# A transformer tower on eight cores: zero products in the last experts' opening, data waits for five barriers, and more products round the quantised layer

**Profiler page.** One profiled execution on the slowest core, in us unless ns is written; L12 is line 12 of the kernel. 1 busy time (PEld: TensorE's weight loads), 2 busy tenths in 40 slices (PEclk: granted clock), 3 DMA queues, 4 the chain that ended last, 5 costly groups with the idle time before them and its releaser, 6 DMA issues.

```text
span 623.8 us, 9037 instructions; the slowest of 8 cores (614.1 to 623.8 us)
## 1 busy us (share of the span) xinstructions
PE 522.1 (84%) x3271; PEld 407.6 (65%) x3271; DVE 442.1 (71%) x809; ACT 334.3 (54%) x697; POOL 122.6 (20%) x151
## 2 busy tenths in 40 slices
PE   3736589277989999999686688997999999999996
PEld 2313277134659999756465444995578757699996
DVE  2377965655777998747699966676666348699874
ACT  1566664435456776467466511654344374676760
POOL 0000000021420000127277722001363134000000
PEclk9955699678999999995667798999999999988888
DMA  8999999899500444400000000695000000025000
GB/s 265 335 347 338 342 343 339 317 323 337 173 2 11 176 171 178 176 1 1 1 0 1 1 0 1 188 323 198 1 3 2 2 1 1 1 88 179 1 1 15
DMA packets 9421, 80.80 MB, mean 130 GB/s; under 512 B 1281, under 2 KB 1826, under 8 KB 2466
## 3 DMA queue, kind: packets, MB, share of 16 engines
q1 hardware_dynamic: 9378, 80.23, 38.0%
HBM read 80.00 MB, written 0.23 MB: 129 GB/s over the span
## 4 chain that ended last, share of the span: by engine, by line
PE 58%; DVE 22%; DMA 5%; ACT 4%; issue 4%; POOL 3%; DVEq 1%; PEldq 1%; ACTq 0%; SPq 0%; POOLq 0%; PEld 0%
PE bank L1670 11%; PE bank L1617 10%; PE bank L311 5%; DMA slot<-in_wte 4%; PE bank L1297 3%; DVE wte_parts L491 3%; DVE arena L2613 3%; PE bank L734 2%; PE bank L1937 2%; PE bank L1933 1%; PE bank L1948 1%; PE bank L376 1%; PE bank L419 1%; PE bank L1285 1%; PE bank L700 1%
## 5 line engine op out<-in xcount | busy, mean ns | idle before, releaser
L311 PE MATMUL bank<-resident 128*128 128x512 bf16 (+1 forms) x306 | 82.1, 403 | 26.8 <-POOL rounded L2240 10.6
L1670 PE MATMUL bank<-split_mem 128*128 128x304 f32 x480 | 78.1, 315 | 2.2 <-DVE split_mem L1786 1.2
L1617 PE MATMUL bank<-split_mem 128*128 128x304 f32 x480 | 77.9, 313 | 0.0
L1670 PEld LDWEIGHTS bank<-split_mem 128*128 128x128 f32 x480 | 72.8, 203 | 4.0 <-issue 2.3
L1617 PEld LDWEIGHTS bank<-split_mem 128*128 128x128 f32 x480 | 72.4, 200 | 1.1 <-issue 1.0
L311 PEld LDWEIGHTS bank<-resident 128*128 128x128 bf16 x306 | 29.7, 104 | 63.8 <-issue 20.3
L463 ACT ACTIVATE slot<-slot 128x896 f32<-128x896 f32 x45 | 42.1, 938 | 12.8 <-DMA slot<-in_wte 12.7
L1786 DVE TENSOR_TENSOR split_mem<-wide,split_mem 128x608 fp32r<-128x608 f32 x48 | 37.9, 790 | 12.2 <-ACT split_mem L1712 11.6
L491 DVE TENSOR_REDUCE wte_parts<-slot 128x3 f32<-128x2688 f32 x12 | 35.3, 2950 | 14.9 <-DMA slot<-in_wte 14.9
L2254 POOL TENSOR_TENSOR arena<-arena 128x608 f32<-128x608 f32 x24 | 35.7, 1487 | 25.1 <-DVE arena L2601 15.8
L2613 DVE TENSOR_TENSOR_SCAN arena<-arena,bank 128x304 f32<-128x304 f32 x48 | 35.0, 771 | 4.5 <-ACT arena L2491 2.3
(11 more groups left out here) (391 smaller groups left out, 1156.8 us busy)
## 6 DMA issues: line engine op xcount, KB each, us to landing
slot<-in_wte SPq DMA_DIRECT2D x27, 1344.0 KB, 16.5
slot<-in_experts SPq DMA_DIRECT2D x24, 1344.0 KB, 7.8
late<-in_late SPq DMA_DIRECT2D x1, 3360.0 KB, 26.3
late<-in_wo SPq DMA_DIRECT2D x1, 1728.0 KB, 16.2
slot<-in_wte SPq DMA_DIRECT2D x3, 448.0 KB, 9.6
rest<-in_rest SPq DMA_DIRECT2D x1, 1281.0 KB, 12.2
arena<-in_patches SPq DMA_DIRECT2D x1, 912.0 KB
arena<-in_w_emb SPq DMA_DIRECT2D x1, 576.0 KB
```

The costliest lines, as they stand in the source:

```text
L311: nc.tensor.matmul(bank[:, b, first:], constants[:, 0:P], constants[:, first:], start=True, stop=True)
L1617: last = nc.tensor.matmul(bank[:, n % 4, 0:TOKENS], r32(w), r32(x), start=(i == 0), stop=(i == len(pairs) - 1))
L1670: last = nc.tensor.matmul(bank[:, y, 0:TOKENS], r32(w2[:, f, own:own + P]), r32(x), start=(e == 0 and f == 0 and i in (0, 3)), stop=(e == ...
```

**Old kernel.**

- time, median of 3 runs: 622.35 us (620.69, 622.35, 635.69)
- the profiled execution's own time: 625.62 us
- span of the profile (slowest core, 0): 623.8 us
- spans of cores 0 to 7, us: 623.8, 623.3, 614.1, 617.5, 615.1, 621.0, 616.1, 616.8
- mean granted TensorE clock of cores 0 to 7: 0.878, 0.888, 0.913, 0.911, 0.913, 0.896, 0.916, 0.910
- busy share of TensorE, VectorE, ScalarE, GpSimd: 84%, 71%, 54%, 20%
- granted clock in 148 to 152 us, cores 1 to 7: 1.00, 1.00, 0.60, 0.82, 0.80, 1.00, 1.00
- granted clock in 560 to 580 us, cores 1 to 6: 0.81, 1.00, 1.00, 1.00, 1.00, 1.00

**Task.**

```python
h = tokens(x)                                       # 38 tokens of 192 features for each image
h = h + L0_attn(layernorm(h))                       # also needs the mean of a 50257 x 192 table
h = h + L0_ffn(layernorm(h))                        # quantised:
    # x_int8 = clip(round(x / 0.02), -128, 127)
    # out = (x_int8 @ weight_int8) * (0.02 * 0.01) + bias
h = h + L1_attn(layernorm(h))                       # 12 heads, rotary, causal
h = h + L1_ffn(layernorm(h))                        # 8 experts, top 2, gelu
h = h + L2_attn(layernorm(h))                       # state space scan
h = h + L2_ffn(layernorm(h))                        # 8 experts with a capacity
h = h + L3_attn(layernorm(h))
h = h + L3_ffn(layernorm(h)):                       # attention of its own, then
    # for e in range(8):
    #     he = gelu(t @ w1[e].T + b1[e]);  ye = he @ w2[e].T + b2[e];  out += cw[:, e] * ye
```

**Modification.** Five barriers (behind the normalisations 3, 4, 5, 7 and 10) become `follow`: VectorE, ScalarE and TensorE wait for the last part of the turned input and for GpSimd's signal, without draining or waiting for each other, and GpSimd only signals. In the second dense experts' stage (`q` is 1) a product of 512 zero-like columns into bank 5 is issued after every second feature tile of the opening and of the first two experts, six in all. In the quantised layer the bias is added to `h` as soon as the normalised tiles have been made, no longer after the quantising; `warm` issues six products instead of five before the layer's own and four behind them. The normalisation behind it issues 11 instead of 8 before its transposes and two behind them.

```diff
+FIRST_REST = 1
...
                     for f in range(OPENED):
                         part(0, f, (2, 3, 4)).then_inc(h_sum.sem, 1)
+                        if q and f % 2:
+                            warm(FIRST_REST, 5)
...
                         part(e, f, range(5)).then_inc(h_sum.sem, 1)
+                        if q and e < 2 and f % 2:
+                            warm(FIRST_REST, 5)
...
         def quant_dve(dve, ch):
+            dve.wait_ge(cnt("normed_ready").sem, cnt("normed_ready", TURNS[2] * TILES).done(TILES - 1))
+            for t in range(TILES):
+                ch.step(nc.vector.tensor_tensor(tile_h(h, t), tile_h(h, t), const("bias_int8")[0:ROWS[t]], ALU.add))
             for j in range(TPAIRS):
                 ...
                 nc.vector.tensor_scalar(quantised[:, :, own], xT[:, :, own], MAGIC, MAGIC, ALU.add, ALU.subtract).then_inc(cnt("quant").sem, 1)
-            for t in range(TILES):
-                ch.step(nc.vector.tensor_tensor(tile_h(h, t), tile_h(h, t), const("bias_int8")[0:ROWS[t]], ALU.add))
             ch.settle()
...
         def quant_pe(pe):
-            warm(5, BANKS - 1)
+            warm(6, BANKS - 1)
...
                 last.then_inc(done.sem, 1)
+            warm(4, BANKS - 1)
...
             def end(self):
                 k = self.k
                 self.eng.drain().then_inc(pool_ended if self.pool else stage_ended, 1)
                 self.eng.wait_ge(stage_ended, 3 * (k + 1))
                 if k >= JOIN_FROM:
-                    self.eng.wait_ge(pool_ended, k - JOIN_FROM + 1)
+                    self.joined += 1
+                    self.eng.wait_ge(pool_ended, self.joined)
                 self.k = k + 1
+
+            def follow(self, ln):
+                self.joined += 1
+                if self.pool:
+                    self.eng.drain().then_inc(pool_ended, 1)
+                else:
+                    self.eng.wait_ge(cnt("xT_ready").sem, cnt("xT_ready", TURNS[ln] * TPAIRS).done(TPAIRS - 1))
+                    self.eng.wait_ge(pool_ended, self.joined)
...
             quant_pe(pe)
             stage.end()
-            ln_pe(pe, 3)
-            stage.end()
+            ln_pe(pe, 3, warmed=11, after=2)
+            stage.follow(3)
...
             ln_pe(pe, 4, cuts=(KA, KB), after=4)
-            stage.end()
+            stage.follow(4)
...
             ln_pe(pe, 5, warmed=18)
-            stage.end()
+            stage.follow(5)
...
             ln_pe(pe, 7, warmed=12)
-            stage.end()
+            stage.follow(7)
...
             ln_pe(pe, 10, cuts=(KA, KB), after=6)
-            stage.end()
+            stage.follow(10)
```

More of the change, by code:

```diff
@@ L2645, in __init__ @@
             def __init__(self, eng, pool=False):
-                self.eng, self.k, self.pool = eng, 0, pool
+                self.eng, self.k, self.pool, self.joined = eng, 0, pool, 0
             def end(self):
@@ L2687, in _ @@
             layer1.prepare(ch)
-            stage.skip(2)
+            stage.end()
+            stage.follow(3)
             layer1.pool(pool, ch)
@@ L2695, in _ @@
             layer2.prepare(ch)
+            stage.follow(5)
+            layer2.pool(pool, ch)
             stage.end()
-            layer2.pool(pool, ch)
-            stage.skip(1)
             experts[1].pool(pool, ch)
```

**Predicted.** TensorE's clock bounds the last experts stage, a serial VectorE, ScalarE and barrier chain the quantised layer. Terms -0.3 - 0.7 - 0.8 + 1.0 = -0.8 us, another -2.8 if cured: about -3, 619.5 us, range 615.0 to 623.5.

**After the run.** The edit hardly moved the run time (-0.39%).

The changed kernel takes 618.36 us (median of 22 executions, 616.82 to 629.71) against 621.56 us of the kernel before (22 executions in the same session, 618.14 to 668.37). The ratio is 0.9961, with a 95% interval of 0.9949 to 0.9973: faster by 2 to 3 us. The profiled execution took 619.83 us. Some executions of either kernel are several us longer because a pair of neighbouring cores, or a whole die, runs at a lower clock; the ratio leaves the most disturbed ones out.

A forecast was written before the change was run, and what follows sets the result against it.

The forecast's parts named there:

- the small terms: Moved bias -0.3, five barriers -0.7, layer 1's clock -0.8, six zero products in the last experts +1.0: sum -0.8 us.
- the clock of TensorE at the start of layer 1: Products round the quantised layer keep TensorE busy, so cores granted 0.61 in 148 to 152 us recover; 0.8 us counted.
- The bias and the four products behind the layer: Quantised layer: moved bias leaves the chain, but four products hold TensorE's side of the next barrier; 0.3 us gained, not 0.8.
- The barriers: Five barriers behind normalisations: each costs little where its last arrival also produces the data; 0.5 to 0.9 us gained.
- The zero products' cost: Last experts' opening: six products of 0.21 to 0.24 us, 1.4 us on the path, perhaps 0.5 hidden; +1.0 us summed.
- what the zero products buy: Last experts stage: cores 0 and 1 may no longer run at 0.81; 2.8 us or somewhat more, one chance in two.
- the cure: Zero products ending the 0.81 clock on cores 0 and 1 late in the run; 2.8 us less, one chance in two.

The follow-up runs named there:

- run 74: Not a label but a count: the unchanged kernel before was run 74 times beside the experiments; in one series of 34 its median was 622.52 us.

**Why the prediction was right, and which step was not.**

The forecast was 619.5 us with a range of 615.0 to 623.5, within 2%; the kernel took 618.36 us, 3.2 us less than the one before. Direction, size and range held. Its steps did not all hold. Nor does its sum give 619.5: 0.8 us gained from the small terms and one chance in two of another 2.8 make 2.2 us on average, which is about 620.2 from the 622.35 us it started from.

**The main cause is the clock of TensorE at the start of layer 1.** Before, half of the cores ran the first products of layer 1 at the lower of the two levels for some microseconds: in the stretch from 148 to 152 us core 0 was granted 0.61 of full speed, a mix of 1.2 and 2.4 GHz, behind idle stretches of TensorE of 1.3, 0.9 and 0.6 us (the prediction spoke of two of about 1.3). These cores took 8.7 us for what takes 7.0. In the eight profiled cores of each of the four kernels without the added products round the quantised layer, 17 of 32 took 8.5 us or more (two of the 17 belong to a pair that was also low over the hundred microseconds behind it). In the six profiled kernels with these products, none of 48 did. The added products alone, with everything else as before, brought the ratio to 0.9947 (0.9908 to 0.9986), although they made the stretch ahead of layer 1 longer by 0.3 us. The Trainium skill, "TensorE: Matmul & The Clock Gate", section "Part 1: The HAM clock gate (the "warmup" mystery)", says that the throttled state is the default and that activity releases it; by that, the trace agrees: busier TensorE in 140 to 148 us (7.30 us instead of 4.86 on core 0), clock 1.00 instead of 0.61 behind it. The prediction counted 0.8 us for this, and in the two profiles the mean over the eight cores fell by 0.85 us here (7.83 to 6.98).

**The time gained more than a mean core did, and layer 1 is only part of the reason.** On one chip the mean span of the eight cores fell by 2.2 us (616.48 to 614.28) and the median time by 4.4 (622.52 to 618.16): the time is that of the slowest core, and the cores stand closer together. A core that loses 1.7 us in layer 1 is a candidate for the slowest. But clocks of single cores also fall in later places. One is the normalisation behind the second experts, where 12 products on constants took 5.30 us on core 5 of the kernel before and 2.76 us on core 7 (start, length, engine, line, in brackets the idle time before):

```profile
434.69 5.30 PE L311 MATMUL bank<-resident 128*128 128x512 bf16 x12 [1.00 <-DVEq L2650]
...
432.67 2.76 PE L311 MATMUL bank<-resident 128*128 128x512 bf16 x12 [1.00 <-DVEq L2650]
```

Core 5 was granted 0.50 there from 435 to 440 us, core 7 1.00. The mean clock of a core over its whole span is a rough sign of such falls. Six single cores in the ten profiles had one under 0.907, low pairs (two neighbouring cores both under 0.895) left out; each of them took 1.3 to 4.5 us longer than the fastest core in the stretches behind layer 1's first products, and three of them had 1.00 in layer 1. In executions without a low pair the slowest core had such a mean clock in 37 of 49 of the kernel before, in 9 of 14 with the products round the quantised layer but the old barriers, in 5 of 8 with the data waits alone, in 8 of 10 with the zero products alone, and in 5 of 48 of the changed kernel with or without its zero products. By this sign the later falls got rarer too, which fits a slowest core that gained more than the mean. Which part of the change does that, and how, is not shown.

**The bias and the four products behind the layer.** Forecast: 0.3 us gained and not 0.8, because the products hold the barrier. The stretch from the table's addition to `h`, ahead of the quantised layer, to layer 1's first product took 12.96 us before, 12.46 with the bias moved alone, 13.25 with the products alone and 12.95 with both: each part pulled the way that was said, and together they gained nothing here, less than the forecast. The 12.74 us of the changed kernel came only with the data waits on top. VectorE's 0.48 us of idle time behind TensorE's queue is the holding of the barrier.

**The barriers.** Forecast 0.5 to 0.9 us for the five. With the data waits alone the mean span of the cores fell by 0.6 us (ratio 0.9972, 0.9942 to 1.0001, which does not quite exclude no gain). A barrier whose last arrival is the producer of the data costs little more than the data's wait: ScalarE's queue stood in the chain for 0.18 us at one of them.

**The zero products' cost.** Forecast +1.0 us; the last stage takes 74.9 us instead of 73.9 on cores at full clock. This was right for the stage. A mean core lost 1.2 us when they were added to the kernel before and gained 0.6 when they were taken out of the changed one. In the time of the changed kernel the cost is not seen: with and without them, on one chip, 618.16 and 618.18 us.

**The step that missed: what the zero products buy.** The prediction took the profiled execution, in which cores 0 and 1 ran the last stage at 0.81, for the usual case, and gave a cure worth 2.8 us or more one chance in two. It also priced the fall too high: 3.8 us for twenty microseconds at 0.81, about 11 for 60. Cores 0 and 1 took 80.0 us from the router's products to the last experts' last product where the others took 73.9, 6.1 us more: the products of 304 columns took 326 ns at 0.81 and 301 at 1.00 (medians of cores 0 and 7), 8% longer at a clock 19% lower. And the fall is not the usual case. The kernel before was run 74 times beside the experiments, and in 49 of these no two neighbouring cores were below 0.895 in their mean clock. In one series of 34 the 20 such executions had a median of 621.67 us, against 622.52 for all 34. A cure had less than 1 us to give to the median. With the zero products taken out of the changed kernel it still took 617.45 us, ratio 0.9937; with the zero products alone the ratio was 1.0000. They bring nothing to the measured gain. That the forecast landed close was in part luck: the smaller spread of the cores, which was in no term of it, gave what the cure had been asked for.

**What stays open.** First, whether the zero products make the low clock rarer. Low pairs were seen in 4 of 40 executions of kernels with the zero products and in 44 of 145 without them, but the 40 were partly taken in other sessions and on other chips; in the one session with enough of both it was 2 of 12 against 25 of 69, and among these 69 the changed kernel without them had 2 of 12 as well. Second, about 1 us of the 2.2 that a mean core gained is not in the differences of the stretches, which sum to -0.22 - 0.85 - 0.55 - 0.35 + 1.0 = -1.0 us. The opening of the kernel, which no edit touches, had a mean of 133.5 to 135.3 us in ten profiles (135.3 before, 134.7 after), so one profile of each kernel can't settle it. Third, why the clocks of single cores fall less often behind layer 1 as well. Fourth, which of the ten added products round the quantised layer are needed, which was not tried.

**What to carry to other kernels.**

Where a short serial stage leaves TensorE idle ahead of a stage that it bounds, fill the idle stretches with products that nobody waits for and read the granted clock of the next stage on every core: the worst core sets the time, and half of the cores can look healthy. Look at the later stages of the slowest core too, since curing one place leaves the others. Keep such products out of the way of a barrier: with them in front of one, a chain made 0.5 us shorter gained nothing. A slow stretch in one profiled execution says how much it costs, not how often it happens: count it over the executions' clocks before pricing a cure.

**What the runs showed of the hardware.**

In two of the ten profiles the clock fell to 0.81 in the last stage, both times on two neighbouring cores together (0 and 1 of before, 4 and 5 of the changed kernel without zero products), while the other two of the same die had 1.00 in the same microseconds. The pair then stayed there to the end of the stage, at a cost of about 6 us. By the mean clocks of all 185 executions with such a record, 48 had neighbouring cores below 0.895: 29 of these a single pair, 16 all four cores of one die, and three a pair or more on both dies. The Trainium skill, "TensorE: Matmul & The Clock Gate", section "Seeing it yourself", tells of a peak-current limiter at 13/16 of the clock that takes a whole die once three of its cores run dense products, and that all-zero operands don't trip. The level agrees (13/16 is 0.8125, the rows have 0.81). The reach doesn't always: in the two profiles it took a pair and left the rest of the die at 1.00, and in 137 of the 185 executions no pair was low by its mean clock, although all eight cores ran the dense products of the last stage.

Whether a core falls to the low level at the start of layer 1 is not decided by the program alone. With the same instructions and the same idle stretches of 1.28, 0.88 and 0.63 us, core 0 of the kernel before had 0.61 in 148 to 152 us and core 7, whose layer 1 begins 1.8 us later, had 1.00 there and in the eight microseconds behind it. In each of the kernels without the added products it was four or five cores of eight.
